# One sequence of 64x64 tiles for the energy, u, gx and w_t x of a fused two-layer cross-attention

## The edit

u is formed per sample on the row group that holds the sample: eight 64x64 tiles per pair with a 64-column moving operand take the place of two 128x128 tiles with a 128-column one. Sample 0's u goes to bank PROJ0, sample 1's to the upper half of bank WTX, and VectorE evicts it with two instructions. The energy is computed in 64x64 tiles, twice as many. TensorE's order is now u(n), energy(n-1), w_t x(k), gx(n), in one sequence named `quadrants`; it begins after the waits that stood ahead of the separate parts. The zeroing of `wtvT` is gone.

```diff
-        wtvT = sb("wtvT", [P, P])
+        wtvT = sb("wtvT", [P, C])
...
-            dve.memset(wtvT[:], 0.0).then_inc(diag_zeroed, 1)
...
-                for e in range(2):
-                    r = rows_of(e)
-                    dve.tensor_copy(wtvT[r, r], psum[r, SETUP_WTV, 0:C]).then_inc(wtv_ready, 1)
+                dve.tensor_copy(wtvT[:], psum[:, SETUP_WTV, 0:C]).then_inc(wtv_ready, 1)
...
             def evict_gx(n):
-                wait(dve, "gx_made" if n == 0 else "u_made", n + 1)
+                wait(dve, "gx_made", n + 1)
...
-                dst = uext[:, n % 2, :, :].rearrange("p j (b c) -> p j b c", b=3)[:, :, 0:3:2, :]
-                dve.tensor_tensor(dst, halfbank(PROJ0, 1).rearrange("p (j b c) -> p j b c", j=2, b=2),
-                                  wtbv[:].rearrange("p (j b c) -> p j b c", j=1, b=1)
-                                  .broadcast_to([P, 2, 2, C]), ALU.add).then_inc(S["u_ready"], 1)
+                for e, at in ((0, PROJ0), (1, WTX)):
+                    ins = dve.tensor_tensor(uext[:, n % 2, :, 2 * e * C:(2 * e + 1) * C],
+                                            psum[:, at, D:D + 2 * C].rearrange("p (j c) -> p j c", j=2),
+                                            wtbv[:].unsqueeze(1).broadcast_to([P, 2, C]), ALU.add)
+                ins.then_inc(S["u_ready"], 1)
...
             def make_u(n):
...
+                landed(pe, x_loaded, n)
                 for j in range(2):
-                    ins = mm(psum[:, PROJ0, D + j * P:D + (j + 1) * P], rows[:, n, j * P:(j + 1) * P], wtvT[:])
+                    for c in range(2):
+                        for e, at in ((0, PROJ0), (1, WTX)):
+                            r = rows_of(e)
+                            ins = mm(psum[rows_of(c), at, D + j * C:D + (j + 1) * C],
+                                     rows[r, n, j * P + c * C:j * P + (c + 1) * C], wtvT[r, :])
                 ins.then_inc(S["u_made"], 1)
...
-            def proj_and_wtx(n, k):
-                wtx(k)
-                make_gx(n)
-                make_u(n)
+            def quadrants(n, k=None):
+
+                make_u(n)
+                energy(n - 1)
+                wait(pe, "u_made", n + 1)
+                if k is not None:
+                    wtx(k)
+                make_gx(n)
...
                 for j in range(2):
-                    for e in range(2):
-                        r = rows_of(1 - e)
-                        ins = mm(halfbank(ENERGY + e, j), ys[r, n, j * P:(j + 1) * P], gx[r, n % 2, :])
-                        if j == 1:
-                            ins.then_inc(S["energy_made"], 1)
+                    for c in range(2):
+                        for e in range(2):
+                            r = rows_of(1 - e)
+                            ins = mm(psum[rows_of(c), ENERGY + e, j * D:(j + 1) * D],
+                                     ys[r, n, j * P + c * C:j * P + (c + 1) * C], gx[r, n % 2, :])
+                            if j == c == 1:
+                                ins.then_inc(S["energy_made"], 1)
...
-            wait(pe, "energy_exp", 16); energy(4); wait(pe, "u_ready", 5); proj_and_wtx(5, 2)
+            wait(pe, "energy_exp", 16); wait(pe, "u_ready", 5); quadrants(5, 2)
...
-            energy(5); wait(pe, "u_ready", 6); proj_and_wtx(6, 3); wait(pe, "mix_normed", 3); mix(4)
+            wait(pe, "u_ready", 6); quadrants(6, 3); wait(pe, "mix_normed", 3); mix(4)
```

More of the change, by code:

```diff
@@ L146, in xattn_two_layers @@
         part_loaded = [sem("part_loaded0"), sem("part_loaded1")]
-        diag_zeroed, ones_ready, ident_ready, zeros_ready, vals_zeroed, neg_bt_ready = map(sem, (
-            "diag_zeroed", "ones_ready", "ident_ready", "zeros_ready", "vals_zeroed", "neg_bt_ready"))
+        ones_ready, ident_ready, zeros_ready, vals_zeroed, neg_bt_ready = map(sem, (
+            "ones_ready", "ident_ready", "zeros_ready", "vals_zeroed", "neg_bt_ready"))
         vec0_turned, vec0_ready, vec_turned, vec_ready, wt_turned, wt_ready = map(sem, (
@@ L559, in _ @@
             dve.tensor_copy(select[:], is_row[:].unsqueeze(2).broadcast_to([P, 2, C])).then_inc(select_ready, 1)
-            dve.wait_ge(diag_zeroed, 1)
             def evict_gram():
@@ L837, in make_u @@
                 if n == 0:
-                    pe.wait_ge(wtv_ready, 2)
+                    pe.wait_ge(wtv_ready, 1)
+                landed(pe, x_loaded, n)
                 for j in range(2):
-                    ins = mm(psum[:, PROJ0, D + j * P:D + (j + 1) * P], rows[:, n, j * P:(j + 1) * P], wtvT[:])
-                ins.then_inc(S["u_made"], 1)
-            def proj(n):
-                make_gx(n)
-                make_u(n)
-            def proj_and_wtx(n, k):
-                wtx(k)
-                make_gx(n)
-                make_u(n)
+                    for c in range(2):
[3 more added lines that the diff above has]
+                                     rows[r, n, j * P + c * C:j * P + (c + 1) * C], wtvT[r, :])
+                ins.then_inc(S["u_made"], 1)
+            def quadrants(n, k=None):
[4 more added lines that the diff above has]
+                    wtx(k)
+                make_gx(n)
             def energy(n):
@@ L999, in _ @@
             pe.wait_ge(gram_ready, 1); turn_vec0(); energy(0); pe.wait_ge(bv_ready, 1); make_wtbv()
[L1000 to L1003, removed]
@@ L1004, in _ @@
-            wait(pe, "u_ready", 4); proj_and_wtx(4, 1); wait(pe, "energy_exp", 12); energy(3)
+            wait(pe, "gx_ready", 1); make_u(0); pe.wait_ge(wtbv_ready, 1); wait(pe, "u_ready", 1); make_u(1)
+            turn_ctx(0, 0); wait(pe, "u_made", 2); make_gx(1); turn_ctx(0, 1); wait(pe, "energy_exp", 4); wait(pe, "u_ready", 2)
+            quadrants(2); mix(0); wait(pe, "energy_exp", 8); wait(pe, "u_ready", 3); quadrants(3, 0); mix(1)
+            wait(pe, "relu_in", 1); wait(pe, "u_ready", 4); wait(pe, "energy_exp", 12); quadrants(4, 1)
@@ L1009, in _ @@
-            wait(pe, "relu_in", 4); turn_vec(); wait(pe, "energy_exp", 24); energy(6); pe.wait_ge(vec_ready, 1)
-            wait(pe, "u_ready", 7); proj_and_wtx(7, 4); wait(pe, "x1t_ready", 2); turn_x1(1)
+            wait(pe, "u_ready", 6); quadrants(6, 3); wait(pe, "mix_normed", 3); mix(4)
+            wait(pe, "relu_in", 4); wait(pe, "u_ready", 7); turn_vec(); wait(pe, "energy_exp", 24)
+            pe.wait_ge(vec_ready, 1); quadrants(7, 4); wait(pe, "x1t_ready", 2); turn_x1(1)
             wait(pe, "mix_normed", 4); mix(5); wait(pe, "keys_ready", 2); make_keys(0, 1)
-            wait(pe, "x1t_ready", 4); turn_x1(2); wait(pe, "relu_in", 5); wtx(5); wait(pe, "energy_exp", 28)
+            wait(pe, "x1t_ready", 4); turn_x1(2); wait(pe, "u_ready", 8); wait(pe, "relu_in", 5); wtx(5); wait(pe, "energy_exp", 28)
```

## What the kernel has to compute

```python
gx     = (w_qk.T @ w_qk) @ x                 # [C, D]
energy = y.T @ gx                            # [D, D]
att    = softmax(energy, axis=-1)
att    = att / (1e-7 + att.sum(axis=rows))   # column sums over the softmax's rows
u      = x.T @ (w_t @ w_v).T + w_t @ b_v     # [D, C]
x1     = x + relu(w_t @ x - u.T @ att + b_t)
```

## Where the time went without the edit

| what | us |
|---|---|
| time, median of 3 runs | 153.01 (150.36 to 153.18) |
| time of the profiled execution | not listed apart from these three |
| span of the profiled execution | 148.2 |
| TensorE matmul busy | 139.5 (94%) |
| VectorE busy | 111.6 (75%) |
| ScalarE busy | 96.1 (65%) |
| GpSimd busy | 84.8 (57%) |

### Profiler output for the unedited kernel

The page is one execution under the profiler, slowest core; times in us unless marked ns, Lnnn a source line. Parts: engine busy times, 40 slices in busy tenths (PEclk is TensorE's granted clock), DMA queues, the critical chain, the costliest instruction groups (busy, mean ns, idle before and its releaser), DMA issues.

```text
span 148.2 us, 3902 instructions
## 1 busy us (share of the span) xinstructions
PE 139.5 (94%) x1432; PEld 106.0 (72%) x1432; DVE 111.6 (75%) x262; ACT 96.1 (65%) x236; POOL 84.8 (57%) x143
## 2 busy tenths in 40 slices
PE   7979999999999999989998899999679999999992
PEld 7656556656654685755666678777569999999992
DVE  2466789989786699999999889759995385866511
ACT  3953585758969678869899999895665027334100
POOL 7206467998876762772688888985935244500000
PEclk9999999999999999999999999999999999999999
DMA  3899700020003000022000000200000021011011
GB/s 84 220 251 277 250 2 0 4 75 2 0 25 105 16 0 0 4 73 75 0 4 2 4 0 4 71 0 4 0 0 0 4 73 35 0 40 35 0 61 45
DMA packets 6629, 6.85 MB, mean 46 GB/s; under 512 B 894, under 2 KB 6036, under 8 KB 6612
## 3 DMA queue, kind: packets, MB, share of 16 engines
q1 hardware_dynamic: 6148, 6.10, 14.7%
q10 hardware_dynamic: 304, 0.26, 0.6%
q0 software_dynamic: 160, 0.26, 0.5%
HBM read 5.57 MB, written 1.05 MB: 45 GB/s over the span
## 4 chain that ended last, share of the span: by engine, by line
PE 66%; DVE 11%; POOL 6%; issue 5%; ACT 4%; DMA 4%; SPq 2%; ACTq 0%; DVEq 0%
PE psum L786 60%; DMA ys<-in_ctx_dram 4%; PE psum L945 2%; DVE ff_lo L734 2%; POOL hidT_lo L377 2%; PE psum L884 2%; DVE ff_hi L732 2%; POOL probs L367 1%; DVE probs L677 1%; ACT hidf L405 1%; SPq L235 1%; PE psum L892 1%; POOL wpj_lo L331 1%; POOL rows L372 1%; DVE rows L699 1%
## 5 line engine op out<-in xcount | busy, mean ns | idle before, releaser
L367 POOL TENSOR_TENSOR probs<-probs,pinv 128x512 f32<-128x512 f32 x16 | 17.4, 1091 | 11.6 <-DVE pinv L692 11.6
L520 ACT ACTIVATE ys<-psum,vec 128x256 f32<-128x256 f32 (+1 forms) x24 | 12.9, 545 | 17.2 <-DVE ff_lo L734 9.9
L456 ACT ACTIVATE att<-psum,nmax 128x256 f32<-128x256 f32 x32 | 14.7, 475 | 9.0 <-DVE nmax L631 9.0
L339 POOL TENSOR_SCALAR us<-uext,rinv 128x128 f32<-128x128 f32 x32 | 13.0, 419 | 9.7 <-DVE rinv L636 9.2
L786 PE MATMUL psum<-wpj_hi,ff_hi 128*128 128x256 f32 x64 | 18.2, 284 | 0.1
L786 PE MATMUL psum<-wpj_lo,ff_hi 128*128 128x256 f32 x64 | 17.8, 278 | 0.0
L786 PE MATMUL psum<-wpj_hi,ff_lo 128*128 128x256 f32 x64 | 17.8, 278 | 0.0
L786 PE MATMUL psum<-hidT_hi,wfc_hi 128*128 128x256 f32 (+1 forms) x48 | 16.0, 333 | 0.8 <-POOL hidT_lo L377 0.8
L732 DVE CAST ff_hi<-ys 128x256 fp32r<-128x256 f32 (+1 forms) x24 | 12.3, 513 | 4.4 <-ACT ys L520 4.4
L734 DVE TENSOR_TENSOR ff_lo<-ys,ff_hi 128x256 fp32r<-128x256 f32 (+1 forms) x24 | 15.0, 625 | 0.8
L786 PE MATMUL psum<-att,us 128*64 128x256 f32 x128 | 15.6, 385 | 0.0
(11 more groups left out here) (124 smaller groups left out, 379.8 us busy)
## 6 DMA issues: line engine op xcount, KB each, us to landing
wstage<-in_L_xattn_fc_w_dram SPq DMA_DIRECT2D x4, 256.0 KB, 4.4
wstage<-in_L_xattn_proj_w_dram SPq DMA_DIRECT2D x4, 256.0 KB, 2.8
out_dram<-rows SPq DMA_DIRECT2D x8, 128.0 KB, 1.7
ys<-in_ctx_dram SPq DMA_DIRECT2D x2, 256.0 KB, 6.9
rows<-in_x_dram SPq DMA_DIRECT2D x1, 512.0 KB, 8.3
rows<-in_x_dram SPq DMA_DIRECT2D x1, 384.0 KB, 4.4
ys<-in_ctx_dram SPq DMA_DIRECT2D x2, 192.0 KB, 4.8
wk<-in_L_xattn_k_w_dram SPq DMA_DIRECT2D x1, 256.0 KB, 5.7
```

The costliest lines, as they stand in the source:

```text
L339: pool.tensor_scalar(us[:, n % 2, e, j, :], uext[:, n % 2, j, e * C:e * C + P], rinv[:, n % 2, e, j:j + 1], 1.0, ALU.mult, ALU.mult).then_ ...
L367: pool.tensor_tensor(half, half, pinv[:, n % 2, HEAD_HALVES[i]].unsqueeze(2).broadcast_to([P, H // 2, C]), ALU.mult).then_inc(S["probs_rea ...
L456: act.activation(att[:, n % 2, e, j, :], halfbank(ENERGY + e, j), ACT.Exp, bias=nmax[:, n % 2, e, j:j + 1], accum_out=rsum[:, n % 2, e, j: ...
L520: act.activation(act_ff[:, k % 2, 0:width], psum[:, FC_BANK[k], 0:width], ACT.Gelu_apprx_tanh, bias=col(FC_B + k % M)).then_inc(S["gelu_re ...
```

## A guess before measuring

TensorE was taken to bound the kernel from about 10 to 55 us. From 153.0 us, a 2.5 to 3 us tile gain, less split eviction and a quarter to a half in waits, nets 1.8 us: 151.2 us, range 148.8 to 153.0.

## On the chip

Run time went up by 1.7%.

| | kernel before | changed kernel |
|---|---|---|
| median, us | 153.07 (4 runs) | 152.27 (4 runs) |
| lowest and highest, us | 150.36, 153.18 | 152.17, 152.73 |
| span of the profiled execution, us | 148.2 | 150.7 |
| TensorE and VectorE busy over the span, us | 139.5, 111.6 | 136.2, 111.6 |
| TensorE idle from 9 to 45 us, us | 36 - 35.38 = 0.6 | 36 - 29.92 = 6.1 |

The two medians can't be set side by side: executions fall on one of two levels, 3 to 4 us apart, three of those four of the kernel before lay on the upper one, and every comparison of times from here on, in the experiments too, counts the lower level alone. So compared, the changed kernel takes 1.0166 times as long, 95% interval 1.0137 to 1.0195: about 2.5 us slower, as the spans say too.

A forecast was written before the change was run, and what follows sets the result against it.

The forecast's parts named there:

- TensorE's time counts in this stretch, because it never idles.: From about 10 to 55 us TensorE is always busy, so its time counts until VectorE's order takes over.
- The new tiles save about 0.4 us per pair.: TensorE's merged sequences: cheaper u and fewer drains save some 0.4 us per pair, 2.5 to 3 us over seven.
- the drain: TensorE's loss between matmuls of different tile shapes, estimated at 0.1 to 0.15 us per seam; the energy's only gain.
- A quarter to a half of the gain turns into waits.: The merged sequence begins only after its last wait, so a quarter to a half of the gain is lost.
- The split eviction costs 0.1 us per pair.: VectorE evicts u in two instructions instead of one of 0.41 us, about 0.1 us more per pair.
- The rival, slower by the joint wait and the split eviction, 154.5 us.: VectorE loses 0.8 us, TensorE's waits cost 0.4 us per pair: 154.5 us; slower by over 2% had chance 0.06.
- the joint wait: Ahead of the energy, TensorE waits for u's eviction and the exponentials together, 0.4 us per pair.

The follow-up runs named there:

- both remedies: The changed kernel with energy(n-1) ahead of the wait for u's eviction, and gx and u evicted right behind the row maxima: 0.9996 times the kernel before.

## Review

### Why the prediction was wrong

The change made the kernel 1.66% slower (interval 1.37 to 1.95%, about 2.5 us); 1.8 us faster was forecast, 151.2 us. The forecast started from 153.0 us, while the kernel before takes about 149.8 us by the measured ratio (152.27 / 1.0166). That the changed kernel's 152.3 us lie within the forecast 148.8 to 153.0 us is therefore luck: the direction was wrong.

**The main cause** is the merged wait. In the changed kernel TensorE may start energy(n-1) only when u(n-1) has been evicted, and VectorE, in its fixed order, evicts u(n-1) only behind the inverse row sums of pair n-2, hence behind its exponentials and behind the work for other pairs that stands there. That closes a loop: energy, maxima, exponentials and VectorE's other work, inverse row sums, eviction, next energy. Six of TensorE's gaps in the changed kernel from 9 to 45 us, 4.6 us together, end right behind an eviction of u. Between two energies of the changed kernel (starts at 27.20 and 32.43 us) 5.23 us pass; between the same two of the kernel before (25.82 and 30.36 us) it was 4.54 us. With these waits alone, and those at the vectors and at the sixth w_t x, put into the kernel before, old tiles and all, it took 152.2 us against 149.6 us (two executions, no interval): 2.6 us, the size of the whole loss; with the energies' waits alone it took 0.96% longer (interval 0.70 to 1.23%). With the changed kernel's evictions only moved forward in VectorE's order the excess fell from 1.66% to 0.61% (interval 0.36 to 0.86%).

Step by step:

- *TensorE's time counts in this stretch, because it never idles.* Right for the old kernel, but a busy TensorE did not mean that it was alone at the limit. The eviction of u(5) ended 0.22 us after energy(5) had begun and 0.85 us before the w_t x that waited for it, so the loop had little slack as it stood, and less than none with the wait put ahead of the energy. In the changed kernel TensorE idled for 6.1 of the 36 us from 9 to 45 us, against 0.6 before.
- *The new tiles save about 0.4 us per pair.* Right per pair, and a little low: u 0.25 us (0.32 was forecast), energy 0.86 (about 1.1 was forecast; the rate that was used, eight instructions in 0.59 us, gives 1.18), w_t x with gx 0.58, in all 1.69 instead of 2.21 us. There are six merged sequences, not seven; over the whole span TensorE's busy time fell by 139.5 - 136.2 = 3.3 us. The Trainium skill says in "TensorEngine Tiling (Array Packing)", Key Properties, that a change of tiling mode drains TensorE. The trace fits: the energy in the shape of its neighbours is 0.2 us shorter for the same columns; no run here separates the drain, forecast at 0.1 to 0.15 us per change of shape, from four tiles at once.
- *A quarter to a half of the gain turns into waits.* This is the step that failed. More than all of it did: TensorE's busy time fell by 3.3 us and the time rose by 2.5 us, while its idle time from 9 to 45 us grew by 5.5 us. The waits were priced as a share of the gain, and not worked out from where VectorE's order lets u's eviction come. The energy's old place, ahead of that wait, had kept the eviction out of the loop.
- *The split eviction costs 0.1 us per pair.* It takes 0.15 us of VectorE, and costs no time that could be measured: with it alone the kernel took 1.0004 times as long (0.9984 to 1.0024).
- *The rival, slower by the joint wait and the split eviction, 154.5 us.* The joint wait was the cause, and cost more than the 0.4 us per pair that it was given (5.5 us more idle time over six sequences); the split eviction was not. The figure does not quite follow from its terms: 153.0 plus 0.8 and seven times 0.4 us, less the gain of 2.5 to 3 us, is 153.6 to 154.1 us.

Where the expected gain went was tried too. With the energy ahead of the wait and the evictions moved forward, both together, the smaller tiles only drew level: 0.9996 times the kernel before (0.9974 to 1.0017). There the uncovered u costs TensorE 0.25 us per pair again, since w_t x and gx write u's banks, and waits for VectorE's x1 normalisation and vectors (0.46 and 0.27 us) follow; where the rest of the gain goes is not shown. The Trainium skill, in "TensorEngine Tiling (Array Packing)", PSUM Bottleneck, warns that tiling speeds up TensorE but not the emptying of PSUM. The trace agrees so far that VectorE, which empties the banks of u and gx, was busy for 111.6 us before and after the change, while TensorE's busy time fell by 3.3 us. Whether another arrangement of banks would turn the tiles' saving into time was not tried.

### What to carry to other kernels

A sequence that is merged to save on seams starts behind the latest of all the waits of its parts. Before merging, follow each wait through the other engine's order to the instruction that releases it, and ask whether that instruction itself hangs on the step that is now queued behind the wait; here the eviction stood behind the exponentials of the energy just before and behind VectorE's work for other pairs. And an engine that is 100% busy may have a second loop right beneath it: read from the rows when each wait is released and how much later the waiting instruction starts, before counting a shorter instruction as time.

### What the runs showed of the hardware

- Short instructions on four tiles are cheap: sixteen 64-column instructions of u took 0.25 us from the first start to the start of what follows (0.32 us in one sequence), 16 ns each, where the short ones of the heads had shown 1.3 us / 64 = 20 ns.
- Idle time put down to "issue" was a wait both times in the changed kernel: the sequences at 11.98 and 32.11 us began 0.1 us behind the ends of u's evictions at 11.88 and 32.01 us. A named releaser can mislead as well: 1.12 us put down to exponentials ended at 16.73 us, 0.1 us behind the end of an eviction at 16.63 us.
- In the profiled execution with both remedies, which took 153.99 us, the sixteen energy instructions at 7.63 us took 1.99 us and those at 29.47 us took 1.09 us, with the granted clock shown as 1.00 in both stretches; in the changed kernel's own profiled execution those at 6.45 us took 1.09 us already. The early matmuls ran at about half the rate, and the row of the clock didn't show it; what set this off is open.
